# Transposed query product with its parts restacked through DRAM, in a fused attention and MLP layer

## The diff under test

The query product has the weights as the standing operand and 256 tokens of x as the moving one, so the query comes out with (dimension, head) on partitions: four parts of 128 rows, the first two being the rotated halves. The rotation uses a table `turn` that is loaded for each group. The split into high and low parts stays on partitions; eight DMAs write the parts to a DRAM buffer, eight others read them back into `q_stack` with the four copies in place, for both tiles at once. The QT transposes and their copies out of PSUM are gone. The x rows for the residual are loaded a second time straight into `x1`. XT goes in two halves through one PSUM bank. The order is a new list over four ages, and all passes are written out, with no hardware loop.

```diff
-RING = 8
+RING = 7
...
+    "sync": """
+        LD:0 QP.0:1 QP.1:1 QS:1 ST:3 LR:1
...
-        q_part = sb("q_part", [P, H, 4, HD])
-        q_stack = sb("q_stack", [P, H, P], F32R)
+        q_cos, q_sin = sb("q_cos", [P, 2, T]), sb("q_sin", [P, 2, T])
+        q_parts = sb("q_parts", [P, 2, 4, T], F32R)
+        q_stack = sb("q_stack", [P, TILES, H, P], F32R)
+        q_bounce = nc.dram_tensor("q_bounce", [2, TILES, 4, QE, H, P], F32, kind="Internal").ap()
...
-            with eng.Fori(0, PAIRS) as j:
-                for n in (BEFORE, BEFORE + 1):
-                    for age, s in order:
-                        step(s, (j, n - age))
-            for n in range(BEFORE + 2 * PAIRS, GROUPS + AGES - 1):
+            for n in range(RAMP, GROUPS + AGES - 1):
                 peeled(n)
...
+            def park_q(g, half):
...
+                wait(sp, stacked[0], g, 0)
+                wait(sp, stacked[1], g, 0)
...
+                for v in range(2):
+                    for a in range(TILES):
+                        sp.dma_start(q_bounce[v, a, 2 * half:2 * half + 2].rearrange("c e h n -> (e h) c n"),
+                                     q_parts[:, v, 2 * half:2 * half + 2, a * P:(a + 1) * P].bitcast(F32)).then_inc(parked[a][0], 16)
+
+            def stack_q(g):
+                wait(sp, s_full, g, 0)
+                for a in range(TILES):
+                    wait(sp, parked[a], g, 64)
+                    for u in range(4):
+                        sp.dma_start(q_stack[u * HD:(u + 1) * HD, a, :, :].bitcast(F32),
+                                     q_bounce[u % 2, a].rearrange("c e h n -> (c e) h n")).then_inc(stacked[a][0], 16)
...
-                    split_product(bank_a, lambda c: xt_hi[:, c, a * P:(a + 1) * P],
-                                  lambda c: xt_lo[:, c, a * P:(a + 1) * P],
-                                  lambda c: wq_hi[:, c, :], lambda c: wq_lo[:, c, :], DC).then_inc(q_full[0], 1)
+                    wait(pe, xt_split, g, 2)
+                    wait(pe, s_merged, g, 0)
+                    for part in (2 * a, 2 * a + 1):
+                        bank = pair[:, a, (part % 2) * T:(part % 2 + 1) * T]
+                        for c in range(DC):
+                            w_hi_c = wq_hi[:, c, part * P:(part + 1) * P]
+                            w_lo_c = wq_lo[:, c, part * P:(part + 1) * P]
+                            nc.tensor.matmul(bank, w_hi_c, xt_hi[:, c, :], start=(c == 0), stop=False)
+                            nc.tensor.matmul(bank, w_lo_c, xt_hi[:, c, :], start=False, stop=False)
+                            last = nc.tensor.matmul(bank, w_hi_c, xt_lo[:, c, :], start=False, stop=(c == DC - 1))
+                    last.then_inc(q_full[0], 1)
...
-                elif what == "QT":
...
                     if r == 0:
-                        wait(pe, qt_copied, g, 4 * a + 4)
-                    else:
+                        wait(pe, kt_copied, g, 1)
+                        wait(pe, stacked[a], g, 64)
+                    if r > 0 or a > 0:
                         wait(pe, s_merged, g, 4 * a + r)
```

More of the change, by code:

```diff
@@ L53 @@
 ROW = HD + ROPE + 1
+QE = HD // 4
 PARTS = 3
@@ L98 @@
[L98 to L102, removed]
@@ new lines @@
+        W.19:0 S.1.3:0 W.20:0 E.1.1:0 O2.0:0 W.21:0 W.22:0 E.1.2:0 W.23:0 PT.1.0:0 E.1.3:0 W.24:0 PT.1.1:0 QH.0:1
+        PT.1.2:0 QH.1:1 PT.1.3:0 W.25:0 KV:1 W.26:0 W.27:0 O2.1:0 W.28:0 X1T.0:0 KT:1 W.29:0 X1T.1:0 S.0.0:1 XT.0:2
+        A1.0:0 S.0.1:1 A1.1:0 E.0.0:1 S.0.2:1 B.0:0 E.0.1:1 S.0.3:1 XT.1:2 A1.2:0 B.1:0 PT.0.0:1 S.1.0:1 E.0.2:1
+        A1.3:0 B.2:0 S.1.1:1 E.0.3:1 A1.4:0 B.3:0 W.30:0 PT.0.1:1 S.1.2:1 E.1.0:1 PT.0.2:1 S.1.3:1 W.31:0 E.1.1:1
+        PT.0.3:1 A1.5:0 A1.6:0 B.4:0 W.32:0 KH:2 E.1.2:1 QH.1:2 QH.0:2 O2.0:1 W.33:0 E.1.3:1 W.34:0 W.35:0 PT.1.0:1
@@ new lines @@
+        WE.12:0 WA.11:0 WA.12:0 XT.1:1 SW.3:0 WE.13:0 S.0.0:0 WA.13:0 S.0.1:0 WE.14:0 S.0.2:0 R.0.0:0 WE.15:0 WA.14:0
+        S.0.3:0 R.0.1:0 KV:1 WE.16:0 WA.15:0 S.1.0:0 R.0.2:0 WA.16:0 WE.17:0 PT.0.0:0 WE.18:0 PM.0.0:0 R.0.3:0 WE.19:0
+        WA.17:0 PT.0.1:0 S.1.1:0 PM.0.1:0 PT.0.2:0 S.1.2:0 WA.18:0 PM.0.2:0 PT.0.3:0 WE.20:0 R.1.0:0 PM.0.3:0 WA.19:0
+        WE.21:0 WA.20:0 S.1.3:0 R.1.1:0 WE.22:0 O3.0:0 WA.21:0 WE.23:0 WA.22:0 Q.0:1 R.1.2:0 WE.24:0 LN1.0:0 PT.1.0:0
+        PM.1.0:0 KH:1 WA.23:0 LNS.0:0 R.1.3:0 PT.1.1:0 WE.25:0 WA.24:0 PM.1.1:0 PT.1.2:0 PM.1.2:0 Q.1:1 WE.26:0
@@ new lines @@
+        PT.1.3:0 PM.1.3:0 WA.25:0 WE.27:0 O3.1:0 WA.26:0 WE.28:0 WE.29:0 LN2.0:0 LN1.1:0 LNS.1:0 WA.27:0 LN2.1:0
+        X1T.0:0 X1T.1:0 S.0.0:1 A1.0:0 A2.0:0 WA.28:0 XT.0:2 S.0.1:1 A1.1:0 R.0.0:1 A2.1:0 S.0.2:1 WA.29:0 WE.30:0
+        S.0.3:1 XT.1:2 A1.2:0 PT.0.0:1 A2.2:0 S.1.0:1 A1.3:0 A2.3:0 R.0.1:1 PM.0.0:1 R.0.2:1 S.1.1:1 R.0.3:1 A1.4:0
+        KV:2 A2.4:0 PT.0.1:1 S.1.2:1 WE.31:0 PT.0.2:1 R.1.0:1 S.1.3:1 PM.0.1:1 WA.30:0 PM.0.2:1 WE.32:0 PT.0.3:1 Q.0:2
+        R.1.1:1 PM.0.3:1 A1.5:0 WA.31:0 KH:2 WA.32:0 A2.5:0 WE.33:0 O3.0:1 R.1.2:1 A1.6:0 Q.1:2 WA.33:0 WE.34:0
@@ L142 @@
+        C.12:0 C.13:0 QS:0 C.14:0 C.15:0 C.17:0 C.16:0 C.19:0 C.18:0 LD:0 LR:0 L.4:0 C.23:0 C.20:0 C.22:0 C.21:0
+        C.24:0 C.25:0 C.26:0 LR:1 C.27:0 LD:2 C.28:0 QP.0:1 QP.1:1 C.29:0 QS:1 C.34:0 C.32:0 C.30:0 C.33:0 C.35:0
+        C.31:0
     """,
@@ L153 @@
+        PV.1:2 G.11:3 U.11:3 S.0.0:1 WO.1:2 S.0.1:1 DN.7:3 DN.8:3 DN.9:3 S.0.2:1 X1T.0:2 DN.10:3 X1T.1:2 S.0.3:1
+        DN.11:3 PT.0.0:1 G.0:2 U.0:2 XT.0:0 S.1.0:1 G.1:2 U.1:2 G.2:2 U.2:2 PT.0.1:1 S.1.1:1 G.3:2 U.3:2 XT.1:0 DN.0:2
+        DN.1:2 S.1.2:1 G.4:2 U.4:2 PT.0.2:1 KV:0 S.1.3:1 G.5:2 U.5:2 PT.0.3:1 Q.0:0 Q.1:0 DN.2:2 G.6:2 U.6:2 PV.0:1
+        G.7:2 KT:0 DN.3:2
     """,
     "scalar": """
-        A1.4:2 A1.5:2 S.1.1:1 E.1.0:1 O2.0:1 S.1.2:1 A1.6:2 B.4:2 E.1.1:1 B.5:2 S.1.3:1 E.1.2:1 PT.1.0:1 B.6:2 XT:0
@@ new lines @@
+        S.0.0:1 LN1.1:2 A1.11:3 LNS.1:2 S.0.1:1 R.0.0:1 A2.11:3 LN2.1:2 S.0.2:1 X1T.0:2 X1T.1:2 Y.0:3 S.0.3:1 R.0.1:1
+        Y.1:3 A1.0:2 PT.0.0:1 A2.0:2 YA.0:3 S.1.0:1 R.0.2:1 A1.1:2 A2.1:2 YA.1:3 XT.0:0 A1.2:2 S.1.1:1 PT.0.1:1 A2.2:2
+        YS.0:3 XT.1:0 A1.3:2 YS.1:3 R.0.3:1 S.1.2:1 A2.3:2 YN.0:3 YN.1:3 PT.0.2:1 S.1.3:1 KV:0 A1.4:2 R.1.0:1 PM.0.0:1
+        KH:0 A2.4:2 PT.0.3:1 Q.0:0 PM.0.1:1 PM.0.2:1 PM.0.3:1 A1.5:2 A2.5:2 A1.6:2 R.1.1:1 O3.0:1 Q.1:0 LN1.0:1 A2.6:2
+        LNS.0:1 PT.1.0:1 A1.7:2 R.1.2:1 A2.7:2 R.1.3:1 PT.1.1:1 PM.1.0:1
@@ L200, in layer_kernel @@
     GROUPS = TOKENS // T
-    BEFORE = AGES + 1
-    PAIRS = (GROUPS - BEFORE) // 2
-    assert TOKENS % T == 0 and PAIRS > 0 and x.shape[1] == D
+    assert TOKENS % T == 0 and GROUPS >= AGES and x.shape[1] == D
     with ExitStack() as ctx:
@@ L305, in hold @@
             eng.sem_inc(passed, 1)
-        x_in = signal("x_in", 32)
+        x_in = signal("x_in", 48)
+        r_in = signal("r_in", 16)
         w_in = [signal(f"w_in_{n}") for n in ("k", "v", "q", "o")]
@@ L338, in layer_kernel @@
         x1t_full = signal("x1t_full", 2)
-        xt_hi_done = signal("xt_hi_done")
-        xt_split = signal("xt_split")
+        xt_hi_done = signal("xt_hi_done", 2)
+        xt_split = signal("xt_split", 2)
         xb_done = signal("xb_done")
@@ L349, in layer_kernel @@
         kt_copied = signal("kt_copied")
-        q_rotated = signal("q_rotated", 2)
-        q_hi_done = signal("q_hi_done", 2)
-        q_split = signal("q_split", 2)
-        qt_copied = signal("qt_copied", 8)
+        q_turned = signal("q_turned", 2)
+        q_rotated = signal("q_rotated")
+        q_rot_hi, q_rest_hi = signal("q_rot_hi"), signal("q_rest_hi")
+        q_rot_split, q_rest_split = signal("q_rot_split"), signal("q_rest_split")
+        parked = [signal(f"parked{a}", 64) for a in range(TILES)]
+        stacked = [signal(f"stacked{a}", 64) for a in range(TILES)]
         prev_copied = signal("prev_copied", 8)
@@ L431, in layer_kernel, with query_part @@
         wo_stage = prob_of[1][:].rearrange("p h n -> p (h n)").rearrange("p (c n) -> p c n", c=HQ)
-        attention_weights = [(wkv_hi[:, :, 0:HD], wkv_lo[:, :, 0:HD], wk_stage), (wkv_hi[:, :, HD:], wkv_lo[:, :, HD:], wv_stage),
-                             (wq_hi[:], wq_lo[:], wq_stage), (wo_hi[:], wo_lo[:], wo_stage)]
+        def query_part(w, c):
+            return w[:, c, :].rearrange("p (d h) -> p d h", h=H)
+        wq_parts = [(query_part(wq_hi, c), query_part(wq_lo, c), wq_stage[:, c, :].rearrange("p (h d) -> p d h", h=H))
+                    for c in range(DC)]
+        attention_weights = [[(wkv_hi[:, :, 0:HD], wkv_lo[:, :, 0:HD], wk_stage)], [(wkv_hi[:, :, HD:], wkv_lo[:, :, HD:], wv_stage)],
+                             wq_parts, [(wo_hi[:], wo_lo[:], wo_stage)]]
         @block.sync
@@ L455, in load_x, with load_rest @@
                 sp.dma_start(pos[:, off % 2, :, :], rows_t[:, ts, :]).then_inc(x_in[0], 16)
+                at = off * T if reg is None else reg * (2 * T) + off * T
+                sp.dma_start(turn[:], turn_d[:, :, bass.ds(at, T)]).then_inc(x_in[0], 16)
+            def load_rest(g):
```

(192 more changed lines are left out.)

121 lines of the change are left out of this document (33 added, 88 removed).

## What the kernel has to compute

```python
q = (x @ Wq).reshape(B, L, 16, 32).transpose(0, 2, 1, 3)
k = (x @ Wk).reshape(B, L, 1, 32).transpose(0, 2, 1, 3)
v = (x @ Wv).reshape(B, L, 1, 32).transpose(0, 2, 1, 3)
q, k = apply_rope(q, 16), apply_rope(k, 16)
scores = einsum('bhqd,bkd->bhqk', q, k[:, 0]) * 32 ** -0.5 + mask
out = einsum('bhqk,bkd->bhqd', softmax(scores), v[:, 0])
x = layernorm(x + out.transpose(0, 2, 1, 3).reshape(B, L, 512) @ Wo + bo)
h = silu(fp8(x @ gate_w) * gate_scale) * (fp8(x @ up_w) * up_scale)   # fp8: weights rounded to float8
x = layernorm(x + fp8(h @ down_w) * down_scale)
```

## The kernel as it stood

| what | value |
|---|---|
| median of 3 runs | 1155.62 us |
| the profiled execution's own time | 1145.59 us |
| its span | 1143.8 us |
| TensorE matmul (PE) busy | 1052.3 us, 92% |
| VectorE (DVE) busy | 874.6 us, 76% |
| ScalarE (ACT) busy | 718.4 us, 63% |
| GpSimd (POOL) busy | 583.0 us, 51% |
| output stores, 16 | first issued at 213.4 us, last at 1140.5 us |
| PE busy in the first 100 us | 51.85 us |
| PE busy from 400 to 800 us | 390.27 us |
| DMA over the span | 31.78 MB, mean 28 GB/s |
| mean granted TensorE clock | 0.969 |

### Its profile

One profiled execution on the slowest core, in us unless ns is written; L12 is line 12 of the kernel. 1 busy time (PEld: TensorE's weight loads), 2 busy tenths in 40 slices (PEclk: granted clock), 3 DMA queues, 4 the chain that ended last, 5 costly groups with the idle time before them and its releaser, 6 DMA issues.

```text
span 1143.8 us, 23733 instructions
## 1 busy us (share of the span) xinstructions
PE 1052.3 (92%) x7969; PEld 852.7 (75%) x7969; DVE 874.6 (76%) x1665; ACT 718.4 (63%) x2029; POOL 583.0 (51%) x738
## 2 busy tenths in 40 slices
PE   3456898999999989998999999999999999999996
PEld 3344676787888778887778778888778878887875
DVE  5788898869787777868778776978778776877864
ACT  3776785656666755756566565666667566666622
POOL 4877785626444363635336363644537354444632
PEclk9587999999999999999999999999999999999999
DMA  5412200100001010100001010000101010010000
GB/s 177 123 56 76 66 1 1 40 1 20 22 1 40 1 42 1 40 1 21 22 1 40 1 42 2 19 22 2 42 1 40 1 42 1 1 40 1 20 20 19
DMA packets 30529, 31.78 MB, mean 28 GB/s; under 512 B 6680, under 2 KB 19376, under 8 KB 30384
## 3 DMA queue, kind: packets, MB, share of 16 engines
q1 hardware_dynamic: 30384, 29.98, 8.2%
HBM read 21.59 MB, written 8.39 MB: 26 GB/s over the span
## 4 chain that ended last, share of the span: by engine, by line
PE 38%; issue 30%; POOL 18%; DVE 9%; DMA 2%; ACT 2%; POOLq 1%; SPq 0%; DVEq 0%; ACTq 0%
POOL prob L1030 6%; PE gu L647 6%; PE gu L648 6%; PE down L661 5%; POOL hid_lo L1039 5%; PE turned L614 4%; PE pair L582 3%; POOL q_part L1024 2%; DMA out<-x 2%; POOL rstd L966 2%; PE pair L570 2%; POOL rstd L968 2%; PE turned L510 2%; PE turned L512 2%; PE turned L511 2%
## 5 line engine op out<-in xcount | busy, mean ns | idle before, releaser
L1039 POOL TENSOR_TENSOR hid_lo<-mlp_tmp,hid_hi 128x256 fp32r<-128x256 f32 x192 | 142.7, 746 | 249.9 <-ACT hid_hi L765 249.5
L1030 POOL TENSOR_TENSOR prob<-prob,recip 128x512 f32<-128x512 f32 x128 | 142.6, 1119 | 156.4 <-DVE recip L855 156.1
L732 ACT ACTIVATE prob<-prob,top 128x128 f32<-128x128 f32 x512 | 198.0, 390 | 21.8 <-DVE top L850 21.8
L647 PE MATMUL gu<-x1t_hi,gate_q 128*128 128x256 f16 x768 | 179.7, 274 | 19.1 <-issue 13.2
L647 PE MATMUL gu<-x1t_hi,up_q 128*128 128x256 f16 x768 | 180.4, 275 | 0.0
L648 PE MATMUL gu<-x1t_lo,up_q 128*128 128x256 f16 x768 | 180.2, 275 | 0.0
L648 PE MATMUL gu<-x1t_lo,gate_q 128*128 128x256 f16 x768 | 178.8, 273 | 0.0
L661 PE MATMUL down<-down_q,hid_hi 128*128 128x512 f32 x384 | 164.2, 428 | 1.0 <-POOL hid_lo L1039 1.0
L661 PE MATMUL down<-down_q,hid_lo 128*128 128x512 f32 x384 | 152.7, 398 | 0.0
L847 DVE COPY_PREDICATED prob<-seen_q,pair 128x512 f32<-128x512 uint8 x128 | 94.1, 735 | 68.8 <-ACT prob L726 67.2
L759 ACT ACTIVATE mlp_tmp<-gu,half_g 128x256 f32<-128x256 f32 x192 | 89.8, 468 | 86.6 <-PE gu L648 73.3
(11 more groups left out here) (110 smaller groups left out, 2473.0 us busy)
## 6 DMA issues: line engine op xcount, KB each, us to landing
xin<-in_L_attn_x SPq DMA_DIRECT2D x16, 512.0 KB, 3.2
out<-x SPq DMA_DIRECT2D x16, 512.0 KB, 2.8
stage<-in_L_ffn_gate_w SPq DMA_DIRECT2D x12, 256.0 KB, 3.1
stage<-in_L_ffn_up_w SPq DMA_DIRECT2D x12, 256.0 KB, 3.4
stage<-in_L_ffn_down_w SPq DMA_DIRECT2D x12, 256.0 KB, 2.6
prob<-in_L_attn_Wq SPq DMA_DIRECT2D x1, 1024.0 KB, 7.9
prob<-in_L_attn_Wo SPq DMA_DIRECT2D x4, 256.0 KB, 6.2
pos<-const_rows SPq DMA_DIRECT2D x16, 49.0 KB, 2.9
```

Source lines behind the costliest of these rows:

```text
L647: nc.tensor.matmul(gu[:, i % 2, u, :], w[:, i, c, :], x1t_hi[:, c, :], start=(c == 0), stop=False)
L732: last = nc.scalar.activation(prob_of[a][:, h, :], prob_of[a][:, h, :], ACT.Exp, bias=top[:, h:h + 1], accum_out=total_of[a][:, h:h + 1])
L1030: nc.gpsimd.tensor_tensor(p4, p4, recip_of[a][:, HQ * r:HQ * r + HQ].unsqueeze(2) .broadcast_to([P, HQ, P]), ALU.mult).then_inc(normalised ...
L1039: nc.gpsimd.tensor_tensor(hid_lo[:, i % HID, :], hid_t[:, i % 2, :], hid_hi[:, i % HID, :].bitcast(F32), ALU.subtract).then_inc(hid_split[ ...
```

## Forecast, written ahead of the run

TensorE was taken to set the time in the steady stretch. From 1155.6 us the sum took 60 for transposes and 16 for the loop, and added 16 for the round trip and 10 for the ramp: 1106 us, range 1078 to 1142.

## Measured

Faster: a run takes 4.7% less time than it did.

The changed kernel takes 1099.78 us, the median of four runs from 1098.51 to 1102.83, against 1154.65 us before: a ratio of 0.9526, with a 95% interval from 0.9499 to 0.9553. It is faster by 54.9 us.

A forecast was written before the change was run, and what follows sets the result against it.

The forecast's parts named there:

- the two sources of the gain: On TensorE: query transposes that disappear, 60 us in 16 groups, and six loop rounds at 2.7 us, up to 16 us.
- Four terms of the sum: Whole kernel: transposes minus 60 us, loop minus 16 us, DRAM round trip plus 16 us, longer ramp path plus 10 us.
- TensorE sets the steady pass: Steady stretch: between 400 and 800 us TensorE waits for other engines under 2 us, so its instruction spacing counts.
- the forecast of 60 us: Query transposes on TensorE: 32 a group, about 3.7 us, or 60 us in 16 groups, disappear.
- The loop: Hardware loop: a TensorE gap each round; removing six rounds at 2.7 us gives up to 16 us.
- Twice as many query matmuls at half the columns cost about the same: Query product: 48 matmuls of 256 columns at 0.12 us replace 24 of 512 at 0.24 us, about 5.7 us a group.
- The forecast's way to a slower time: Round trip takes 30 us, TensorE stalls 5 to 6 us a group, weight loads hold matmuls 1 us more: 1175 us.
- The round trip: Query through DRAM each group: some 25 us with rotation and split, nearly hidden by about 24 us of other TensorE work.
- The reads alone: Round trip's read back from DRAM, 2 MB for each group: estimated at 8 us, by 512 KB in about 3 us.
- the allowance: Round trip in each group: 1 us a group allowed for what is not hidden, 16 us.
- The ramp: Start of the kernel: a longer path, where nothing hides the round trip, costs 10 us.

## Looking back

### Why the prediction was right

The forecast was 1106 us, within 1078 to 1142; it came to 1099.8 us. The direction, the limit and the two sources of the gain were right. Four terms of the sum were off in size, by 9 to 16 us each; that the sum came within 6 us is luck, because their errors nearly cancel.

**TensorE sets the steady pass: right, and the main cause of what was measured.** After the change it waits 3.1 us in 723, and a pass fell from 63.9 us (inside a loop round) to 60.24 us. Putting 32 idle transposes a group back on TensorE, with everything else as changed, brought the pass to 63.4 us and the time up by 44.3 us, to 1144.1 us. So the deleted transposes are the largest cause, worth some 44 us, and the forecast of 60 us was a third too high. It took the two pieces of the chain that it had, 0.87 to 1.02 us for eight, for all 32 of a group and all 16 groups alike; in the run with them put back sixteen take 1.75 us, so 3.5 us a group, of that only 3.1 us lengthens a pass, and the three groups whose queries are made in the ramp cost 3.2 us together.

**The loop: right in kind, too small in size.** The kernel before with all its passes written out, and nothing else changed, took 1127.3 us, 25.2 us less than on the same chip with the loop; the forecast took 16 us. It multiplied the idle gap, 2.7 us, by six rounds. The trace of before has five such gaps between the first and the 13th store, 13.2 us in all, and its five long passes are 18.3 us too long: behind three of the gaps the granted clock falls to 0.5 to 0.7 of full speed for about 4 us. The dearest crossing costs 4.7 us, 3.0 us of them idle. The slow stretch behind a gap was not in the sum; and the timed executions of before were some 9 us longer than the profiled one, whose gaps the sum used. They also show a lower granted clock: of 13 on one chip the shortest, 1147.9 us, had 0.968 as its mean and the longest, 1156.7 us, 0.961. So more such stretches are likely in them, but no trace shows one. The Trainium skill names a reason why such a gap can arise ("Runtime: NRT & Kernel Launch", Instruction fetch mechanics): a taken branch to a target outside the prefetched pages waits until that page is fetched. The trace agrees as far as it goes: the gap ends on nothing that the profile shows, it is gone without the loop, and the queues that carry instructions moved three packets in the 3.2 us of one crossing, as against five in the 40 us before it. That PE waited for one of them, no run here shows.

**Twice as many query matmuls at half the columns cost about the same: right.** They come every 0.12 us, 5.8 us a group against 5.6 us. The forecast's way to a slower time had each held by its own weight load; that did not happen. (Its figure for that way, 1175 us, leaves out its own 10 us for the ramp: its terms add up to 1186 to 1202 us.) The Trainium skill gives the gap of a single matmul at the full clock as its columns over 2.4 plus 2.5 ns ("TensorE: Matmul & The Clock Gate", Back-to-back issue gap), 109 ns for 256 columns; the 0.12 us of the trace are a tenth above it.

**The round trip: its length was about right, its cost was not.** The forecast took 25 us for the trip through DRAM with the rotation and the split, and 24 us of other work on TensorE to cover it, and allowed 1 us a group, 16 us. In the trace it is about 26 us from the start of the rotation to the last read landed, 25 us from the end of the query product to the first scores, and PE waits for the transfer in no steady pass. (The reads alone were put at 8 us, which 512 KB in 3 us does not give for 2 MB; from their first issue to the last landing they took 11 us.) The step that failed is the allowance: it charged the difference of the two lengths to every group, although the trip begins before the product ends, and the measured cost is 0.

**The ramp: 23 us instead of 10 us, and the reason given fails.** The forecast said that nothing hides the round trip there. With the reads left out for the first two groups the first store came at 238.7 us, against 236.5 us with them and 213.4 us in the kernel before. With eight chunks of weight rounding moved behind the first scores it came at 257.3 us, and at 245.4 us when the reads were left out as well. So the trip would cost about 12 us if nothing filled it, and the list fills all but 3.6 us of it with rounding. In the traces the time from the first query product to the first scores grew from 15 to 34 us. The delay is already there at VectorE's first mask of scores (28 us: 66.9 us against 39.1 us), and is 17 us at the eighth, 24 us at the next group's first and 23 us at the first store. Which part of the new list costs it was not settled: the split of Wq in four pieces (5.1 us against 2.7 us), the first query product 5 us later, and the next group's transposes and rotation steps placed ahead of the first scores were not tried apart. Nor was the clock: from 50 to 100 us the granted clock is 0.50 of full speed in the changed kernel and 0.73 in the kernel before, with PE busy for 19.7 and 31.2 us of the 50. Whether that is a cause of the delay or only follows from it is open.

The whole, by runs: 25 us from the loop, 44 us from the transposes, and between the two kernels with equal work on TensorE (before written out, and changed with the transposes back) 11 us gained in the passes and the tail, for which the forecast's sum had no term, and 26 us lost in the ramp. That makes 54 of the 54.9 us, so the transposes and the loop are the main causes, and the longer ramp takes back about as much as the loop cost.

### What to carry to other kernels

Where TensorE runs without a gap, count its instructions at the spacing that the chain of waits shows, not at their durations: 32 transposes that last 0.27 us each in the trace were worth 3.1 us a pass. A transfer through DRAM in place of work on the limiting engine can be free if the order puts enough other work between its two ends; test a suspected latency by leaving the transfer out before changing the order around it. A hardware loop around a tight pipeline can empty it at every round, and the clock may fall behind the gap (here in three of five crossings): look for passes of alternating length.

### What the runs showed of the hardware

- A crossing of a loop round could cost more than its gap: 3.0 us of idle PE, then 4 us at a granted clock of 0.56 to 0.59. The length of the gap alone did not decide it: in the same execution the clock also fell behind a gap of 2.48 us and stayed full behind gaps of 2.50 and 2.67 us.
- Weight loads that last about 0.19 us each in the trace stand ahead of matmuls that follow each other every 0.12 us, for 48 in a row. So the duration of a load in the trace is not the time by which it holds the stream.
- In the changed kernel DMA moved 96.4 MB in place of 31.8 MB, at a mean of 88 GB/s over the span, and no steady pass waited for it.
